# Reordering the last attention batch's tail against the first coupling-network layers

### Which function is being tuned?

```python
x = layernorm(x + attention(x))            # x1
gf = sigmoid(gelu(gelu(mean(x1) @ gc_w1 + b) @ gc_w2 + b) @ gc_w3 + b)     # global net
for _ in range(3):
    tf = sigmoid(gelu(gelu(gelu(out @ w1 + b1) @ w2 + b2) @ w3 + b3) @ w4 + b4)
    coupling = 0.1 + adaptive_range * (0.7 * gf + 0.3 * tf - 0.5) * 2.0
    out = out + coupling * twist(out)      # twist: the quarters of the width, turned
x = layernorm(x1 + network(x1))
```

### What does the change do?

TensorE: the turn of the last batch's heads moves behind dense1 block 3 of half cycle 0, the output projection moves behind the first dense2, and the turn of the last batch's x1 moves ahead of dense3(0). ScalarE: the GELU of dense1 blocks 2 and 3 moves ahead of the copy of the turned heads, and the copy of x1 into X0 moves ahead of gelu3(0). The wait of dense3(0) on the last residual add goes, since the turn of x1 ahead of it now implies it.

```diff
             def dense3(u):
                 for c in range(2):
                     pe.wait_ge(gelu2_done[c], u + 1)
-                if u == 0:
-                    pe.wait_ge(n_["summed_done"], BATCH)
                 for j in range(2):
                     reach(pe, tanh_done[j], u)
...
             turn_x1(last_b - 1, MC)
-            dense1(0, 0, True, 2)
+            dense1(0, 0, True, 2, 3)
             turn_heads(last_b, MA)
-            dense1(0, 0, True, 3)
+            dense2(0, 0)
             output_projection(last_b, MA)
-            dense2(0, 0)
             dense2(0, 1)
             global_net(0, 1)
             dense1(1, 1, True, 0)
             global_net(0, 2)
+            turn_x1(last_b, S[1][:, 0, :])
             dense3(0)
-            turn_x1(last_b, S[1][:, 0, :])
             global_net(0, 3)
             dense1(1, 1, True, 1)
             spread_z(0)
...
             gelu1(0, 0)
             keep_x1(BATCH - 2, MC)
+            gelu1(0, 1)
             copy_heads(BATCH - 1, MA)
-            gelu1(0, 1)
             gelu2(0, 0)
             gelu2(0, 1)
             global_net(0, 1)
             global_net(0, 2)
+            keep_x1(BATCH - 1, S[1][:, 0, :])
             gelu3(0)
-            keep_x1(BATCH - 1, S[1][:, 0, :])
             global_net(0, 3)
```

### What did one profiled run look like?

How to read it: one execution, slowest core, us unless ns; L and a number is a source line. 1 busy time by engine, 2 the same in 40 slices (tenths; PEclk the granted TensorE clock), 3 DMA queues, 4 the chain that set the end, 5 groups by cost and what they waited for, 6 DMA issues and landing times.

```text
span 248.1 us, 11299 instructions
## 1 busy us (share of the span) xinstructions
PE 227.5 (92%) x4477; PEld 120.4 (49%) x4478; DVE 209.7 (85%) x799; ACT 216.4 (87%) x316; POOL 49.8 (20%) x95
## 2 busy tenths in 40 slices
PE   7569889999999999999999999898999999998970
PEld 2233544746646557466465574563633222223970
DVE  3899998999999999999999999843544797999992
ACT  2586989999999999999999999998868789886784
POOL 8010121311222113112221131120110000000772
PEclk9997999999999999999999999999999999999998
DMA  4304195283643525505615434291301566570146
GB/s 120 97 1 100 32 134 124 51 107 86 147 105 89 127 70 125 143 21 137 158 43 127 113 78 106 63 129 14 79 0 42 124 133 129 129 169 3 42 128 169
DMA packets 58252, 23.55 MB, mean 95 GB/s; under 512 B 42960, under 2 KB 56176, under 8 KB 58224
## 3 DMA queue, kind: packets, MB, share of 16 engines
q1 hardware_dynamic: 57936, 23.16, 42.3%
q10 hardware_dynamic: 288, 0.02, 0.1%
HBM read 4.96 MB, written 2.10 MB: 28 GB/s over the span
## 4 chain that ended last, share of the span: by engine, by line
PE 78%; DVE 9%; ACT 5%; issue 3%; DMA 2%; ACTq 0%; DVEq 0%
PE O L661 12%; PE O L648 11%; PE S L780 9%; PE M L431 4%; PE M L696 4%; PE S L529 4%; PE S L519 3%; PE M L682 3%; PE S L574 3%; PE S L790 3%; PE S L550 3%; PE O L668 3%; PE S L823 3%; DMA qk<-parts 2%; ACT h L1052 2%
## 5 line engine op out<-in xcount | busy, mean ns | idle before, releaser
L962 ACT ACTIVATE probs_late<-S 128x1024 f32<-128x1024 f32 x64 | 62.3, 1028 | 5.5 <-PE S L550 4.3
L962 ACT ACTIVATE probs_past<-S 128x1024 f32<-128x1024 f32 x64 | 62.6, 1044 | 0.6 <-PE S L519 0.3
L648 PE MATMUL O<-probs_past,values 128*32 128x512 f32 x256 | 35.0, 616 | 4.9 <-ACT o_sb L968 2.2
L1643 POOL TENSOR_TENSOR mixed<-values,own 128x120 f32<-128x120 f32 x32 | 15.8, 514 | 90.9 <-DVE values L1272 90.9
L661 PE MATMUL O<-probs_late,mixed 128*32 128x128 f32 x512 | 26.4, 279 | 0.0
L661 PE MATMUL O<-probs_late,values 128*32 128x128 f32 x512 | 25.7, 273 | 0.0
L1518 DVE SCALAR_TENSOR_TENSOR cY<-coup,ratio,Y 128x256 f32<-128x256 f32 x48 | 21.0, 480 | 4.8 <-ACT coup L1061 4.5
L780 PE MATMUL S<-X,cn_w 128*64 128x512 f32 x96 | 24.4, 608 | 0.0
L431 PE MATMUL M<-w_proj,xT_in 128*32 128x224 f32 x256 | 16.6, 381 | 3.1 <-issue 3.1
L962 ACT ACTIVATE probs_middle<-S 128x1024 f32<-128x1024 f32 x16 | 16.7, 1045 | 0.0
L1526 DVE SCALAR_TENSOR_TENSOR X<-cY,local_gain,X 128x512 f32<-128x512 f32 x20 | 15.0, 752 | 0.7
(11 more groups left out here) (174 smaller groups left out, 516.5 us busy)
## 6 DMA issues: line engine op xcount, KB each, us to landing
Y<-X SPq DMA_DIRECT2D x48, 128.0 KB, 2.3
xT_in<-in_xT SPq DMA_DIRECT2D x16, 128.0 KB, 2.5
x_res<-in_x SPq DMA_DIRECT2D x16, 128.0 KB, 2.3
out<-result SPq DMA_DIRECT2D x16, 128.0 KB, 1.9
qk<-parts SPq DMA_TRANSPOSE x16, 4.2
future_in<-in_future SPq DMA_DIRECT2D x1, 176.0 KB, 2.7
w_o<-in_w_o SPq DMA_DIRECT2D x2, 64.0 KB, 2.6
cn_w<-in_cn_w SPq DMA_DIRECT2D x2, 64.0 KB, 3.2
```

The costliest lines, as they stand in the source:

```text
L648: mm = pe.matmul(O[32 * g:32 * g + 32, :], values[p][:, 0, g, s, at:at + 32], probs_past[:, s, g, :], start=m == 0, stop=False)
L962: act.activation(dst, S[TILE_BUFFER[n]][:, :, :], ACT.Exp).then_inc(exp_done[n], 1)
L1643: last = pool.tensor_tensor(mixed[p][:, :, :, :, at:at + OUTROW].rearrange("p k g s d -> p k (g s) d"), values[p][:, t, :, :, PAD:PAD + OU ...
```

### How fast was the old version?

| | |
|---|---|
| time, median of 3 runs | 250.1 us (249.97 to 250.31) |
| the profiled execution's own time | 249.97 us |
| its span, first to last instruction | 248.1 us |
| TensorE (PE) busy | 227.5 us, 92% |
| ScalarE (ACT) busy | 216.4 us, 87% |
| VectorE (DVE) busy | 209.7 us, 85% |
| GpSimd (POOL) busy | 49.8 us, 20% |
| chain that ended last, by engine | PE 78%, DVE 9%, ACT 5%, issue 3%, DMA 2% |
| mean granted TensorE clock | 0.988 of full speed |

### What was predicted before the run?

The prediction took TensorE to bound the kernel where the change acts; two new waits, 0.3 + 0.95 = 1.25 us at spread_z, carry to the end: 250.1 + 1.3 = 251.4 us, range 250.7 to 252.0.

### Did it help?

Run time went up by 0.57%.

The changed kernel takes 251.62 us (median of 8 runs, 251.42 to 252.62) against 250.25 us (8 runs, 249.97 to 251.15) for the kernel before: a ratio of 1.0057, 95% interval 1.004 to 1.0075. That is 1.37 us slower, 250.25 to 251.62, and within what was predicted.

What follows compares the result with a forecast made beforehand.

Steps and rivals of the forecast that it cites:

- The sum: At spread_z: 0.3 us lost before the projection plus 0.95 us idling for x1, 1.25 us later.
- The new order can save nothing on TensorE.: Where the change acts, TensorE's pieces stand end to end and none is removed; the order can only bring waits.
- First wait: TensorE's output projection waits for ScalarE's copy of the turned heads, behind block 3's GELU; TensorE loses about 0.3 us.
- x1 late by as much as the projection: Last batch's layernorm hangs on the output projection and moves by the same 1.25 us; x1 ready near 187.55.
- Second wait: TensorE reaches the turn of x1, now ahead of dense3, near 186.6 and idles another 0.95 us for x1.
- The shift reaches the end.: Behind spread_z: no work could start sooner, so the delay reaches the end, 250.1 + 1.3 = 251.4 us.
- Slack in the later handovers: ScalarE-TensorE handovers behind spread_z absorb the delay; time stays at 250.1 us (within 0.2%: chance 0.07).
- An earlier dense2(0,1): Block 3's earlier GELU lets dense2(0,1) through sooner; time stays at 250.1 us (within 0.2%: chance 0.07).
- The lost wait of dense3 on the last residual add is worth nothing.: At dense3: the dropped wait on summed_done was long met, so losing it is worth nothing.

### Why was the prediction right?

The reordering made the kernel 1.37 us slower (250.25 to 251.62 us; forecast 251.4, range 250.7 to 252.0), and the main cause is the one forecast: TensorE's wait for the last batch's x1, which the new order puts ahead of dense3 after making x1 late. In the profile that wait is 0.91 us out of the 1.25 us lost in the stretch from the first dense1 of half cycle 0 to spread_z(0), which grew from 10.98 to 12.23 us. With the same order but a turn that does not wait for x1, the kernel took 250.71 us (before, beside it: 250.45) and that stretch fell to 11.26 us. The sum came out at 1.25 us like the stretch, but that exact hit is luck: two of its terms were too large, and a third was missing.

- **"The new order can save nothing on TensorE."** Right in sum. Before, TensorE was busy for all 13.00 us between 177 and 190 us, at a granted clock of 1.00; after, for 11.89 us at the same clock, and the 1.11 us between them is 0.20 + 0.91, the two waits. In its parts the order does matter a little: dense1 blocks 2 and 3 took 1.01 + 1.01 us with the heads between them and 1.87 us in one go, but the two halves of dense2 took 1.87 us in one go and 1.01 us each where the projection stood between them. What the change saves in one place it loses in the other.
- **First wait, for ScalarE's copy of the heads: forecast 0.3 us, measured 0.20 us.** The mechanism was right and the size a little off. The forecast put two dense1 blocks at 1.01 us each, 2.02 together; in the changed kernel the eight matmuls took 1.89 us in one go, and the copy began 0.09 us before the end that the profile gives for the GELU ahead of it (183.34 against 182.32 + 1.11 us). With the copy put back ahead of the GELU this wait was gone and the stretch was 11.99 us instead of 12.23, though the median of that kernel's four runs, 252.12 us, does not show the gain.
- **x1 late by as much as the projection: forecast 1.25 us, measured 1.09 us.** From the first dense1 to the end of the normalize it is 186.29 - 177.55 = 8.74 us before and 187.57 - 177.74 = 9.83 us after. The output projection starts 1.04 us later. Of this, 0.85 us is left when the heads are copied ahead of the GELU, so it comes from TensorE's own order, with half of dense2 now ahead of the projection. Most of the difference from the forecast has the same source as in the first wait.
- **Second wait, for x1: forecast 0.95 us, measured 0.91 us.** TensorE was free at 186.71 us and dense3's inputs were ready at 186.28 us, yet it began the turn at 187.62 and dense3 at 188.06 us. The waiting turn held up a dense3 that was ready. This agrees with the Trainium skill, PSUM — Partial Sum Buffer, section "Engine vs sequencer instructions", by which matmuls start and complete in program order.
- **What the sum did not have: 0.12 us.** From the turn to spread_z it took 2.35 us; in the kernel before, the same pieces, with dense3 first, took 188.53 - 186.30 = 2.23 us. By the chain of waits 0.07 us of it is the turn (0.44 instead of 0.37 us) and 0.05 us dense3 (0.59 behind the turn instead of 0.54 ahead of it). So the 1.25 us of the stretch are three parts. TensorE comes 0.22 us later to the turn: 8.97 us behind the first dense1 in the kernel whose turn does not wait, where the kernel before had that point of the order, there the start of dense3, after 8.75 us. It waits there for 0.91 us, and it takes 0.12 us longer from there on.
- **"The shift reaches the end."** Right. From spread_z(0) to the last activation it is 56.04 us in both profiles. Slack in the later handovers, which could have taken up the delay, did not show. An earlier dense2(0,1), the other way to no slowdown, had nothing to win: before, it followed dense2(0,0) without a gap.
- **"The lost wait of dense3 on the last residual add is worth nothing."** Right: before, the add was over at 183.30 + 0.42 = 183.72 us, and dense3 began at 186.30 us.
- **Neither half does it alone.** With only the turn moved ahead of dense3 in the kernel before, the stretch grew by 0.16 to 0.17 us, of which 0.05 us is waiting for x1 (251.11 and 250.57 us where the kernel before took 250.45 and 250.28, neither clear of the noise). With only the late heads and projection, it grew by 0.66 us (251.0 us where the kernel before took 250.45, ratio 0.9996 to 1.0038, so that here too it is the stretch that shows it). Together they cost 1.25 us, more than 0.17 + 0.66 = 0.83. Before, x1 was ready 0.55 us ahead of its turn (186.29 against 186.84 us), while dense3 ran. The early turn alone gives this cover up but hardly needs it, and the late x1 alone is covered by it in part; with both moves nothing covers the lateness.

In the two profiles the executions took 249.97 and 251.43 us, 1.46 us apart: of this 1.25 us lies in the stretch, 0.19 us ahead of it, where both kernels run the same work, and nothing behind spread_z(0). Of the 1.37 us between the medians, 1.25 is thus shown in the stretch. The remaining 0.12 us is less than the variation of the attention part, and no cause is claimed for it.

### What carries over to other kernels?

Where the chain of waits shows one engine end to end, reordering its work removes none of it, and is apt to open gaps. For each piece moved, follow the longest path that hangs on it through the other engines (here projection, residual, layernorm: 3.0 us), and ask what now stands behind its return in the in-order queue. Two moves that are each nearly free can be dear together, when one makes an operand late and the other takes away the work that covered for it. When the effect is half a per cent, measure a stretch of the profile from start to start beside the medians.

### What was not expected of the hardware?

- **The attention part varies from launch to launch in one kernel, the later part hardly at all.** In two profiles of the same unchanged kernel the first dense1 of half cycle 0 began at 177.55 and 177.27 us; over the eight profiles, in which the program ahead of that point is the same, it began between 177.09 and 178.28 us. The stretch behind it repeated to 0.01 us in both kernels that were profiled twice (10.98 and 10.98 us; with only the turn early 11.15 and 11.14). Differences are there in the first 100 us: an input projection of the attention part began at 98.65 us before, at 98.08 us in the unchanged kernel's second profile and at 99.07 us in the latest of the eight. They still change behind that point, as the 0.57 us between the first two were 0.28 us by the first dense1. The granted clock does not order them: between 10 and 30 us it was 0.91, 1.00 and 0.90 in these three, but also 0.88 in the earliest (97.88 us) and 1.00 in one at 98.63 us. What causes it stays open.
- **A turn that started after a wait took longer here than one that followed another matmul.** From the start of the turn of x1 to the start of the next matmul the chain has 0.44 us in the five profiles where TensorE had waited, and 0.37 us in the three where it had not. The Trainium skill, Perfetto Trace Analysis, section "Tensor Engine Instruction (MATMUL, LD_WEIGHTS)", says that the profiler estimates a matmul's end from its size; the 0.07 us here is a difference between two starts. Why a turn takes longer after a wait is not shown.
- **A group of matmuls cost more when it was cut in two.** Eight matmuls of dense1 or dense2 took 1.87 us from the first's start to the next piece's, and twice four took 2.02 us, at a granted clock of 1.00.
